# Two-layer decoder: both self-attentions accumulate the values of two heads in one 32-column tile

**Profile.** How to read it: one execution, slowest core, us unless ns; L and a number is a source line. 1 busy time by engine, 2 the same in 40 slices (tenths; PEclk the granted TensorE clock), 3 DMA queues, 4 the chain that set the end, 5 groups by cost and what they waited for, 6 DMA issues and landing times.

```text
span 2408.0 us, 45778 instructions
## 1 busy us (share of the span) xinstructions
PE 2141.2 (89%) x14920; PEld 1473.6 (61%) x14920; DVE 1397.4 (58%) x4650; ACT 1228.7 (51%) x4284; POOL 792.2 (33%) x721
## 2 busy tenths in 40 slices
PE   5885699999999999999976999968877999999898
PEld 3553567777777777777755888855554454554343
DVE  4665455666666666666661000028875776776676
ACT  4774455555555555555531112227773677677211
POOL 2333655555555555555501222223331000000000
PEclk9998799999999999999997999989999999999899
DMA  9920000000000000000007776620000000000000
GB/s 212 193 27 15 8 8 8 12 10 10 12 12 12 13 12 12 12 13 5 5 9 218 216 227 192 179 62 1 0 1 30 17 13 19 13 13 1 6 12 13
DMA packets 93631, 111.54 MB, mean 46 GB/s; under 512 B 9682, under 2 KB 86308, under 8 KB 93220
## 3 DMA queue, kind: packets, MB, share of 16 engines
q1 hardware_dynamic: 85892, 100.34, 15.6%
q0 software_dynamic: 7584, 9.21, 2.2%
HBM read 95.07 MB, written 31.12 MB: 52 GB/s over the span
## 4 chain that ended last, share of the span: by engine, by line
PE 63%; issue 21%; DVE 7%; ACT 5%; POOL 2%; DMA 1%; SPq 0%; DVEq 0%; POOLq 0%; ACTq 0%
PE bank L1772 17%; PE bank L1638 10%; PE bank L1932 6%; PE bank L1945 6%; PE bank L1798 5%; PE bank L1889 5%; PE bank L2082 5%; ACT arena L1430 4%; PE bank L1728 2%; PE bank L1784 2%; DVE arena L855 2%; PE bank L1825 1%; PE bank L2104 1%; PE bank L1651 1%; ACT arena L1456 1%
## 5 line engine op out<-in xcount | busy, mean ns | idle before, releaser
L1638 PE MATMUL bank<-ident,arena 112*122 112x112 f32 (+5 forms) x3140 | 417.9, 268 | 169.5 <-ACT arena L1456 33.4
L1638 PEld LDWEIGHTS bank<-ident,arena 112*122 112x122 f32 (+5 forms) x3140 | 345.1, 140 | 303.5 <-issue 149.3
L1489 ACT ACTIVATE arena<-arena 112x488 f32<-112x488 f32 x256 | 180.4, 705 | 368.5 <-DVE arena L1128 368.4
L1580 ACT ACTIVATE arena<-bank,arena 125x112 f32<-125x112 f32 x768 | 264.7, 393 | 121.6 <-DVE arena L1290 120.9
L717 POOL TENSOR_TENSOR arena<-arena,power 122x8 f32<-122x8 f32 (+1 forms) x160 | 262.6, 1641 | 113.6 <-DVE arena L1153 111.6
L1772 PE MATMUL bank<-c_rounded 128*122 128x512 f32 x768 | 290.9, 409 | 7.3 <-DVE X L1174 7.3
L1128 DVE CUSTOM_DVE_ANT_0 arena<-bank,arena 112x488 f32<-112x488 f32 x256 | 170.2, 665 | 159.7 <-PE bank L1798 150.1
L1160 DVE COPY arena<-bank 122x448 f32<-122x448 f32 x256 | 160.3, 626 | 148.8 <-PE bank L1638 146.9
L1430 ACT ACTIVATE arena<-arena 112x112 f32<-112x112 f32 x512 | 192.6, 381 | 76.6 <-DVE arena L855 76.5
L664 POOL TENSOR_TENSOR arena<-arena 112x448 f32<-112x448 f32 x128 | 120.4, 941 | 254.9 <-DVE arena L863 254.8
L1207 DVE TENSOR_SCALAR arena<-bank,arena 128x256 f32<-128x256 f32 x42 | 18.4, 481 | 300.5 <-PE bank L1945 300.5
(11 more groups left out here) (220 smaller groups left out, 4160.0 us busy)
## 6 DMA issues: line engine op xcount, KB each, us to landing
arena<-in_L_ffn_w SPq DMA_DIRECT2D x42, 1024.0 KB, 5.3
sorted_rows<-const_blank_rows SPq DMA_DIRECT2D x1, 16254.0 KB, 97.3
arena<-in_ctx SPq DMA_DIRECT2D x32, 375.0 KB
arena<-sorted_rows SPq DMA_DIRECT2D x21, 258.0 KB, 4.5
weights<-in_L_xattn_Wkv SPq DMA_DIRECT2D x1, 2048.0 KB, 13.2
weights<-in_L_ffn_We SPq DMA_DIRECT2D x2, 1024.0 KB
X<-in_x SPq DMA_DIRECT2D x1, 1792.0 KB, 9.6
token_sums<-X SPq DMA_DIRECT2D x1, 1792.0 KB, 10.5
```

Source lines behind the costliest of these rows:

```text
L1489: act.activation(c0_P[h % 2], c0_P[h % 2], ACT.Exp, bias=c0_neg[s][:, h:h + 1], scale=-1.0, accum_out=c0_sum[s][:, h:h + 1]).then_inc(sems ...
L1580: ins = act.activation(c1_P[c][:, j, g * L:(g + 1) * L], bank[u % 4][0:CTR, g * L:(g + 1) * L], ACT.Exp, bias=c1_neg[:, c, at:at + 1], acc ...
L1638: return pe.transpose(dst, src, ident[0:rows, 0:rows])
```

**Starting point.**

| | before |
|---|---|
| median of 3 runs | 2412.04 us |
| the profiled execution | 2409.8 us, span 2408.0 us |
| PE (TensorE) busy | 2141.2 us (89%) |
| DVE (VectorE) busy | 1397.4 us (58%) |
| ACT (ScalarE) busy | 1228.7 us (51%) |
| POOL (GpSimd) busy | 792.2 us (33%) |

**Task.**

```python
qkv = x @ w_qkv                                    # (16, 112, 768), in layer 1 with biases and rotary angles
attn = softmax(q @ k.T * scale + bias)             # per head, 112 x 112
out = attn @ v                                     # per head, 112 x 16
x = x + concat(out over heads) @ w_proj + b_proj   # (112, 256) @ (256, 256)
```

**Patch.** The values of even heads are written to columns 0 to 15 of their 32-column tile, and those of odd heads to columns 16 to 31; the other half of each tile stays zero. Two value matmuls, of an even and of the next odd head, add into the same 32 rows of PSUM. The output of a sequence has two chunks of 128 full rows in place of four half-empty ones, in the natural order of the columns. So the copy from PSUM has 224 columns in place of 448, the projection has two matmuls in place of four, and its weight is loaded as it is, by one transfer in place of four, into a tile that needs no zeroing. The number of value matmuls stays 16 per sequence. Unused space keeps all other tiles where they were.

```diff
-CONSTS, A0_LOADS, C0_LOADS, L1_LOADS = 10, 6, 14, 27
+CONSTS, A0_LOADS, C0_LOADS, L1_LOADS = 10, 3, 14, 24
...
-        at_oT, at_y = [t(128, H // GR, L) for _ in two], [t(L, D) for _ in two]
+        at_oT, at_y = [t(128, KC, L) for _ in two], [t(L, D) for _ in two]
+        t(128, 2 * KC * L)
...
-                  (a0_bproj, bcast(a["L0_attn_b_proj"], L)), *head_rows(a0_proj, "L0_attn_w_proj")]
+                  (a0_bproj, bcast(a["L0_attn_b_proj"], L)), (a0_proj, a["L0_attn_w_proj"].rearrange(chunked, p=128))]
             assert len(a0) == A0_LOADS
-            sp.wait_ge(slots_zeroed, 1)
...
-            l1 += head_rows(a1_proj, "L1_attn_Wp") + head_rows(c1_o, "L1_xattn_Wo")
+            l1.append((a1_proj, a["L1_attn_Wp"].rearrange(chunked, p=128)))
+            l1 += head_rows(c1_o, "L1_xattn_Wo")
...
-                    sp.wait_ge(slots_zeroed, 3)
+                    sp.wait_ge(slots_zeroed, 1)
...
-            gp.memset(a0_proj, 0.0).then_inc(slots_zeroed, 1)
...
-                for padded in (a1_proj, c1_o):
-                    gp.memset(padded, 0.0).then_inc(slots_zeroed, 1)
+                gp.memset(c1_o, 0.0).then_inc(slots_zeroed, 1)
...
-                    dst = at_v[s][:, :, 0:DH]
-                    src = bank[5][0:L, 0:D].rearrange("p (h d) -> p h d", d=DH)
+                    dst = at_v[s].rearrange("p h x -> p (h x)").rearrange("p (m y d) -> p m y d", y=4, d=DH)[:, :, 0:4:3, :]
+                    src = bank[5][0:L, 0:D].rearrange("p (m y d) -> p m y d", y=2, d=DH)
...
-                        act.copy(at_oT[s].rearrange("p c k -> p (c k)"), bank[6][:, 0:H // GR * L])\
+                        act.copy(at_oT[s].rearrange("p c k -> p (c k)"), bank[6][:, 0:KC * L])\
...
-                        for c in range(H // GR):
-                            for g in range(GR):
-                                h = GR * c + g
-                                ins = pe.matmul(bank[6][32 * g:32 * g + 32, c * L:(c + 1) * L], at_v[s][:, h, :],
-                                                at_PT[s][:, h, :], start=True, stop=True)
+                        for o in range(KC):
+                            for odd in two:
+                                for g in range(GR):
+                                    h = 8 * o + 2 * g + odd
+                                    ins = pe.matmul(bank[6][32 * g:32 * g + 32, o * L:(o + 1) * L], at_v[s][:, h, :],
+                                                    at_PT[s][:, h, :], start=odd == 0, stop=odd == 1)
...
-                        for c in range(H // GR):
+                        for c in range(KC):
                             ins = pe.matmul(bank[4][0:L, 0:D], at_oT[s][:, c, :], w_proj[:, c, :],
-                                            start=c == 0, stop=c == H // GR - 1)
+                                            start=c == 0, stop=c == KC - 1)
```

More of the change, by code:

```diff
@@ L171, in decoder @@
         w0 = carver(weights, WEIGHTS)
-        a0_qkv, a0_proj, a0_bproj = w0(128, KC, 3 * D), w0(128, H // GR, D), w0(L, D)
+        a0_qkv, a0_proj, a0_bproj = w0(128, KC, 3 * D), w0(128, KC, D), w0(L, D)
+        w0(128, KC * D)
         c0_q, c0_kv = w0(128, KC, INNER), w0(128, KC, 2 * INNER)
@@ L180, in decoder @@
         w1 = carver(weights, WEIGHTS)
-        a1_qkv, a1_proj, a1_bproj, a1_bqkv = w1(128, KC, 3 * D), w1(128, H // GR, D), w1(L, D), w1(L, 3 * D)
+        a1_qkv, a1_proj, a1_bproj, a1_bqkv = w1(128, KC, 3 * D), w1(128, KC, D), w1(L, D), w1(L, 3 * D)
         c1_q, c1_kv, c1_o = w1(128, KC, D), w1(128, KC, 2 * D), w1(128, H // GR, D)
@@ L909, in values @@
                     else:
-                        ins = v.tensor_tensor(dst, src, a1_bqkv[:, 2 * D:3 * D].rearrange("p (h d) -> p h d", d=DH), ALU.add)
+                        ins = v.tensor_tensor(dst, src, a1_bqkv[:, 2 * D:3 * D].rearrange("p (m y d) -> p m y d", y=2, d=DH), ALU.add)
                     ins.then_inc(sems["at_v_ready"][s], 1)
```

**Forecast.** The prediction took a loop of waits between ScalarE, TensorE and VectorE in both self-attentions as the bound: 0.68 + 0.19 = 0.87 us per sequence, so 2412 - 28 - 1.5, about 2383 us, range 2375 to 2394 us.

**Effect.** Change in run time: -1.1%.

The kernel after took 2386.1 us (median of 4 runs, 2383.01 to 2387.36) against 2411.96 us before (4 runs, 2409.03 to 2413.94): 25.9 us less, ratio 0.9889 with a 95% interval of 0.9874 to 0.9905. In the two profiled executions the span fell from 2408.0 to 2381.2 us.

What follows compares the result with a forecast made beforehand.

Steps and rivals of the forecast that it cites:

- The loop: In both self-attentions no engine is full; waits between ScalarE, TensorE and VectorE through copy, transposes, projection, residual set the cycle.
- The copy, 0.19 us: ScalarE's copy of the self-attention output, halved in columns, falls from near 0.52 to 0.33 us: about 0.19 us per sequence.
- The cap on the projection: In self-attention, the reciprocal also waits for ScalarE's last exponents, so only some 0.68 of the projection's 0.87 us come through.
- The sum: Whole kernel: 28 us for 32 sequences and 1.5 us at the start, off 2412 us, or about 2383 us.
- the start: At the kernel's start, three fewer issues of 0.43 us and no wait for zeroing give back 1 to 2 us.
- The other side: Self-attention: idler TensorE gets its lower clock, transposes and projection double, adding 58 us, about 2441 us; chance of slower 0.03.

**Why the prediction was right, with one term too large.**

**The main cause.** The kernel is faster by 25.9 us (2411.96 to 2386.1 us) because two pieces of the loop of waits that every one of the 32 self-attention sequences goes through got shorter: ScalarE's copy of the output and TensorE's output projection. With both put back to their old length the kernel took 2411.15 us, ratio 1.0005 to the kernel before (0.9995 to 1.0014), although the values of two heads were still added into one tile. With the copy alone put back it took 2392.75 us, with the projection alone 2405.27 us; per steady sequence these are 0.19 and 0.61 us, together the 0.80 us that the change brings.

**The loop was read right.** The prediction took the copy, the transposes of the next queries and keys, the projection, the residual (VectorE adds the projection to X) and the reciprocal of the softmax sums from the chain of waits and held them to be what sets a sequence, though no engine was full. The two runs with one piece put back bear this out: the copy's 0.19 us came back whole, and with the longer projection the chain went through projection and residual again. In the terms of the Trainium skill ("Perfetto Trace Analysis", section "Optimization Strategy"), one looks at the gaps of an engine within one regime and asks which instruction ends them. Read so, the gap that matters is VectorE's ahead of the residual: it waits there for the projection, 2.78 us in the trace before and 1.74 us in that after.

**The copy, 0.19 us: right.** It fell from 516 to 327 ns (medians over 32 copies). The Trainium skill ("ScalarE: Activation LUTs", section "Step-by-step: what each stage is for") gives 0.833 ns per element of a row for activation functions; an estimate from that page is 224 x 0.833 = 187 ns for the 224 columns saved, and the trace agrees with its 189 ns for a copy.

**The cap on the projection: right in kind, its size a little too large.** The projection got 0.87 us shorter, and the prediction let only 0.68 us through, since the reciprocal also waits for ScalarE's last exponents, which hang on the transposes and not on the projection. In the trace of after exactly this wait has appeared: the reciprocal at 103.16 us is released by exponents that end at 103.12 us. Cutting the projection by half once more, by leaving out part of its sum, left the sequences of layer 0 at 11.01 and 10.81 us against 11.02 and 10.80 us.

But the measured gain of the projection is 0.61 us for each sequence and not 0.68. This is the term that was mis-sized: the cap was read from one sequence, and the two sequences of one loop body differ. In the one that was read, the reciprocal started 0.75 us after the exponents ended (97.93 and 97.18 us), with the branch of VectorE's loop in between; in the other the distance is only 0.59 us (109.65 and 108.86 + 0.20 = 109.06 us):

```profile
105.49 0.43 ACT arena L1456
...
109.65 0.18 DVE arena L863
```

```profile
108.86 0.20 ACT L1430 ACTIVATION_READ_ACCUMULATOR arena<-arena 112x1 f32 x1
```

After the change some 0.04 us are left of either. From the end of the copy to the reciprocal it was 3.95 us (93.98 to 97.93 us) and 3.73 us (105.92 to 109.65 us), and it is 3.23 and 3.17 us. So the gain behind the copy is 0.72 us in one and 0.56 us in the other, 0.64 us on average, and with 0.19 us for the copy near the 0.80 to 0.82 us that the copies' distances show.

**The sum: some 3 us too large.** The prediction gave 28 us for 32 sequences, "less a little" for which it took off nothing, and 1.5 us for the start: 29.5 us against 25.9 us in the medians and 26.8 us in the two profiled executions. Between the first and the last copy the two layers gave 11.0 + 12.5 = 23.5 us and behind the last copy 1.3 us, together 24.8 us of the 28. About 2 us of the difference are the smaller gain for each sequence (32 x 0.07 us), the last 1 us lies at the ends of the pipelines. Before the first copy it was 2.0 us in these two traces. The start itself is uncertain: the first copy came at 44.2 to 45.7 us in five traces of kernels with the new loads, 1.3 to 2.8 us ahead of the 47.0 us of the one trace before.

**The other side came only at an edge.** The strongest way to a slower kernel was a lower clock for a TensorE with more idle time, 58 us in all. The kernel after is granted full speed through the steady sequences of both layers. At the end of layer 0, where the pipeline empties, the clock falls in both kernels, but in the kernel after it stays low: for the projection of the last sequence it is 0.50, and its four records take 2.05 us, where before it had come back to 1.00 and its eight took 1.98 us. For that sequence the halving of the projection is used up. Nothing is lost behind it: from the last copy of layer 0 to the first of layer 1 it took 1416.42 us against 1416.48 us.

One step further the clock falls inside a layer: with half the projection left out, four sequences of layer 1 lost 1.3 to 1.5 us each to stretches at 1.2 GHz, and the kernel took 2392.66 us, 6.6 us more than with more work. The Trainium skill ("TensorE: Matmul & The Clock Gate", section "A second HAM failure mode: psum-queue depth-cycling") tells of a clock that goes back and forth when TensorE idles briefly and often between groups of matmuls. The trace of that run has such idle times, of 0.2 to 1.3 us between groups; but the kernel after has nearly the same, up to 1.2 us, and keeps full speed in layer 1, so that they are the cause is not shown.

**What to carry to other kernels.**

A shorter instruction is worth, per pass of the loop, the time until the next wait would end without it: look up when the other inputs of the instruction that follows are ready, and cap the gain there. Where a loop body holds two copies of the work, read both and take the mean. Once a second engine sets the end of the wait, further cuts on the first bring nothing; here one more cut went with a lower granted clock in places and a kernel 6.6 us slower.

**What the runs showed of the hardware that was not expected.**

With half of the projection left out, the granted clock fell to 0.50 for some 3.4 us in single sequences of layer 1, and not in the steady ones of layer 0. In the sequence of layer 1 ahead of the first fall no idle time of TensorE was longer than 1.23 us, and the kernel after has an idle time of 1.23 us at the same place and keeps full speed. The other sequences of layer 1 kept full speed until the pipeline emptied. Less work for TensorE and other data came together in that run, and what brought the clock down stays open.
